# A selective-scan layer on one core: four of every sixteen output products gathered by accumulating transfers

**Profiler page.** How to read it: one execution, slowest core, us unless ns; L and a number is a source line. 1 busy time by engine, 2 the same in 40 slices (tenths; PEclk the granted TensorE clock), 3 DMA queues, 4 the chain that set the end, 5 groups by cost and what they waited for, 6 DMA issues and landing times. The chain is left out here.

```text
span 26729.1 us, 210573 instructions
## 1 busy us (share of the span) xinstructions
PE 23698.6 (89%) x62228; PEld 10828.6 (41%) x62228; DVE 22926.2 (86%) x19937; ACT 13469.1 (50%) x26394; POOL 16813.9 (63%) x9347
## 2 busy tenths in 40 slices
PE   4999999999999999999999998888888888888888
PEld 2444444444444444444444444333333333333333
DVE  7998999899989998989999988788788878887888
ACT  3666666666666666666666665333233323332332
POOL 3777777777777777777777776444444444444444
PEclk9999999999999999999999999999999999999999
DMA  3222222222222222222222222000000000000000
GB/s 141 80 79 78 79 80 78 79 81 80 78 79 80 79 79 79 80 79 79 79 80 79 78 79 74 22 25 22 24 23 25 25 22 22 25 25 22 22 25 24
DMA packets 475004, 1597.76 MB, mean 60 GB/s; under 512 B 37904, under 2 KB 237968, under 8 KB 338688
## 3 DMA queue, kind: packets, MB, share of 16 engines
q1 hardware_dynamic: 473856, 1584.29, 16.7%
HBM read 1445.74 MB, written 138.41 MB: 59 GB/s over the span
## 5 line engine op out<-in xcount | busy, mean ns | idle before, releaser
L518 POOL TENSOR_TENSOR hc<-hh,c_wide 128x1024 f32<-128x1024 f32 x4096 | 9642.2, 2358 | 3957.8 <-DVE hh L768 3956.3
L768 DVE TENSOR_TENSOR_SCAN hh<-dA_ps,hh 128x1024 f32<-128x1024 f32 x4096 | 9350.2, 2283 | 275.1 <-ACT dA_ps L563 275.1
L853 PE MATMUL y_ps<-hc,ident 128*128 128x512 f32 x16384 | 7883.8, 604 | 0.0
L563 ACT ACTIVATE dA_ps<-delta,decay 128x511 f32<-128x511 f32 x8192 | 5316.3, 681 | 1801.9 <-DVE hh L768 1797.2
L759 DVE TENSOR_TENSOR hh<-du,B_ps 128x1022 f32<-128x1022 f32 x4096 | 4928.8, 1203 | 741.6 <-PE B_ps L843 637.1
L853 PEld LDWEIGHTS y_ps<-hc,ident 128*128 128x128 f32 x16384 | 3167.6, 194 | 2991.4 <-issue 2687.5
L1473 POOL TENSOR_TENSOR q_old<-q_old,src 128x1024 f32<-128x1024 f32 x384 | 1020.9, 2659 | 2565.9 <-DVE q_old L1543 2565.9
L1680 PE MATMUL work_a<-sn,taps 128*128 128x508 f32 (+2 forms) x4608 | 2081.9, 592 | 157.5 <-ACT ot L1379 157.5
L843 PE MATMUL B_ps<-bc,select 96*128 96x512 bf16 x4096 | 1593.9, 389 | 563.5 <-DVE hh L759 550.4
L1680 PE MATMUL work_b<-sn,taps 128*128 128x508 f32 (+2 forms) x4608 | 2009.9, 589 | 41.0 <-issue 29.8
L886 PE MATMUL G<-xi,conv_of 128*128 128x512 f32 x4096 | 1925.3, 592 | 3.0 <-ACT xs L607 2.3
(11 more groups left out here) (200 smaller groups left out, 36349.7 us busy)
## 6 DMA issues: line engine op xcount, KB each, us to landing
c_wide<-c_dram SPq DMA_DIRECT2D x1024, 1024.0 KB, 4.6
xh<-x_dram SPq DMA_DIRECT2D x240, 384.0 KB, 4.9
stat_x<-in_x SPq DMA_DIRECT2D x32, 2048.0 KB, 7.4
xt<-in_x SPq DMA_DIRECT2D x128, 512.0 KB, 5.7
xr<-in_x SPq DMA_DIRECT2D x128, 512.0 KB, 5.7
x_dram<-x SPq DMA_DIRECT2D x128, 512.0 KB, 6.7
xres<-x_dram SPq DMA_DIRECT2D x128, 512.0 KB, 5.8
out<-ot SPq DMA_DIRECT2D x128, 512.0 KB, 3.5
```

The source lines that it names most:

```text
L518: tt(hc[:, v % HC], hh[:, v % HH], c_wide[:, v // CG % 2, v % CG].unsqueeze(1).broadcast_to([P, MH, T]), ALU.mult).then_inc(hC_done.sem, 1)
L563: last = nc.scalar.activation(dA_ps[:, v % 2, k, 1:T], delta[:, t % 2, m, 1:T], ACT.Exp, scale=decay[:, m, n:n + 1])
L768: nc.vector.tensor_tensor_scan(states, dA_ps[:, v % 2].rearrange("p k t -> p (k t)"), states, 0.0, ALU.mult, ALU.add).then_inc(scan_done.s ...
L853: last = nc.tensor.matmul(y_ps[:, k], ident[:], hc[:, v % HC, k], start=(n == 0), stop=(n == N - 1))
```

**Old kernel.**

| | us |
|---|---|
| median of 3 runs | 26727.42 (26726.87 to 26733.95) |
| the profiled execution's own time | 26730.99 |
| its span | 26729.1 |
| TensorE busy in the span | 23698.6 (89%) |
| VectorE busy | 22926.2 (86%) |
| GpSimd busy | 16813.9 (63%) |
| ScalarE busy | 13469.1 (50%) |

**Computes.**

```python
dA = jnp.exp(d_t[..., None] * A)
h = dA * h + (d_t * u_t)[..., None] * B_t[:, None, :]
y = jnp.einsum('bdn,bn->bd', h, C_t)
```

**Modification.** Of each 16 states, those with n = 3, 6, 9 and 12 are no longer added to y_ps one by one. The product of state 3 is written straight to a tile y_apart (one per half); those of 6, 9 and 12 go to hc as before, and GpSimd then issues a DMA that adds the hc tile (128 x 1024 float32, 512 KB) into y_apart. Each of these transfers waits for the one before. TensorE adds y_apart to y_ps once, with the product of state 15. Waits for free buffers follow.

```diff
--- before.py
+++ after.py
@@ -242,6 +242,8 @@
     NU = 2 * N
     CG = 4
     HH, HC = 6, 4
+    APART = (3, 6, 9, 12)
+    ADDS = len(APART) - 1
 
     xt = sb("xt", [P, Q, C])
     gy = sb("gy", [P, Q, C])
@@ -272,6 +274,7 @@
 
     hh = sb("hh", [P, HH, MH, T])
     hc = sb("hc", [P, HC, MH, T])
+    y_apart = sb("y_apart", [P, 2, MH, T])
 
     xr = sb("xr", [P, Q, C])
     z2 = sb("z2", [P, Q, C])
@@ -324,6 +327,7 @@
     carried = signal("carried", 2)
     first_done = signal("first_done", 2)
     c_stored = signal("c_stored", 16)
+    apart_added = ctx.enter_context(nc.semaphore("apart_added"))
     c_loaded = [ctx.enter_context(nc.semaphore(f"c_loaded{i}")) for i in range(2)]
     dA_ready = signal("dA_ready", NU)
     first_put = signal("first_put", NU)
@@ -382,6 +386,16 @@
             for s in range(NU):
                 yield g, s, g * NU + s
 
+    def is_apart(v):
+
+        return v % N in APART
+
+    def wait_added(eng, v):
+
+        k = v // N * ADDS + APART.index(v % N)
+        if k:
+            eng.wait_ge(apart_added, 16 * k)
+
     @block.sync
     def _(sp):
         def load_x(t):
@@ -514,9 +528,29 @@
             wait_unit(pool, scan_done, v)
             if v % CG == 0:
                 pool.wait_ge(c_loaded[v // CG % 2], 16 * (v // CG // 2 + 1))
-            wait_unit(pool, y_acc, v - HC)
-            tt(hc[:, v % HC], hh[:, v % HH],
+            t, i, h, n, half = place(v)
+            if n == APART[0]:
+                wait_unit(pool, y_acc, v - NU + N - 1 - n)
+                out = y_apart[:, h]
+            else:
+                if v >= HC and is_apart(v - HC) and (v - HC) % N != APART[0]:
+                    wait_added(pool, v - HC)
+                elif v >= HC and not is_apart(v - HC):
+                    wait_unit(pool, y_acc, v - HC)
+                elif v >= 2 * HC:
+                    wait_unit(pool, y_acc, v - 2 * HC)
+                out = hc[:, v % HC]
+            tt(out, hh[:, v % HH],
                c_wide[:, v // CG % 2, v % CG].unsqueeze(1).broadcast_to([P, MH, T]), ALU.mult).then_inc(hC_done.sem, 1)
+            if n in APART[1:]:
+                wait_unit(pool, hC_done, v)
+                if n == APART[1]:
+                    wait_unit(pool, hC_done, v - n + APART[0])
+                    if v >= N:
+                        wait_added(pool, v - n + APART[-1] - N)
+                else:
+                    wait_added(pool, v - 3)
+                pool.dma_start(y_apart[:, h], hc[:, v % HC], accum_op=ALU.add).then_inc(apart_added, 16)
 
         for g, s, v in slots():
             f, u = g + 1, g - 1
@@ -849,9 +883,13 @@
             elif n == 0:
                 wait(pe, y_evac, t - 1, KD)
             wait_unit(pe, hC_done, v)
+            if n == N - 1:
+                wait_added(pe, v - n + APART[-1])
+                for k in range(MH):
+                    nc.tensor.matmul(y_ps[:, k], ident[:], y_apart[:, h, k], start=False, stop=False)
             for k in range(MH):
                 last = nc.tensor.matmul(y_ps[:, k], ident[:], hc[:, v % HC, k], start=(n == 0), stop=(n == N - 1))
-            last.then_inc(y_acc.sem, 1)
+            last.then_inc(y_acc.sem, 2 if n - 1 in APART else 1)
 
         def front_T(t, k):
             if k == 0:
@@ -1011,7 +1049,7 @@
             if is_chunk(g) and v + 2 < NG * NU:
                 spread_B(v + 2)
             y = v - 3
-            turn = y >= 0 and y < NG * NU
+            turn = y >= 0 and y < NG * NU and not is_apart(y)
             if turn and y % N:
                 add_y(y)
             stage(g, s)
```

**Effect.** Change in run time: +1.1%.

The kernel became slower: 27,018 us, the median of 4 runs (27,013 to 27,025), against 26,731 us before (26,727 to 26,734). The ratio is 1.0108, with a 95% interval of 1.009 to 1.0125. That is 288 us more, while TensorE has 3,072 matmul records fewer in the whole program (62,228 before, 59,156 after).

What follows compares the result with a forecast made beforehand. TensorE and VectorE were taken to bind the first layer in turns through the single B_ps tile. VectorE's waits shrinking by 570 us, less 100 us for GpSimd, gave 26,260 us, between 25,820 and 26,820.

Steps and rivals of the forecast that it cites:

- VectorE's work stays and only its waits can shrink: First layer: VectorE's waits for B_ps, y_ps and dA, 189 us in 2000, shrink by 70, or 570 us over the layer.
- TensorE loses 11.6 us of work a chunk: First layer: three of sixteen y additions leave TensorE, at 1.93 us each; 1,480 us in all.
- 50 of the 78.5 us in 2000 that VectorE waits for B_ps would go: Slots 6 to 12 and 28 to 31: TensorE catches up in heavy stages; the rest of the wait hangs on ScalarE.
- 20 of the 34.2 us that it waits for dA would go: Chunk's boundary: ScalarE gets its last gate earlier, so VectorE waits some 20 us less in 2000.
- the added sum, right before VectorE's read, would be offset by TensorE's shorter lag: Twice a chunk: the added sum, 1.93 us, offsets the shorter lag, so the y_ps wait of 76.4 us gains little.
- GpSimd might cost 100 us: Six transfer issues a chunk, three in slots 22 to 28 where GpSimd has extra work; some 100 us taken off.
- late transfers were the strongest way to a slower kernel: Transfers hold GpSimd 3 us or more, or land after 12 us; hc late, TensorE waits; about 27,100 us.

**Why the prediction was wrong.**

The forecast was 26,260 us, between 25,820 and 26,820, from the thought that TensorE's missing additions shorten VectorE's waits by some 570 us, less 100 us for GpSimd. The kernel took 27,018 us.

**The main cause is TensorE's own new order, and not the transfers.** With TensorE's matmuls placed as after the change and no transfer at all, the kernel took 27,030 us; with the transfers and TensorE's order of before, 26,741 us, against 26,733 us for the kernel before, run beside it. Two things in that order cost the time.

1. **The granted clock.** In slots 22 and 25 of each chunk TensorE had little else to do than the addition that was taken out. In the chunk that was read its clock is at half, 1.2 in place of 2.4 GHz, from slot 23 to slot 27 (0.53 on average over 22 us), where it was full before the change. In all 2778 us passed at half clock in the first 16,400 us, 563 before. Two matmuls of zeros a chunk in slots 22 and 25 brought that down to 386 us and the kernel from 27,018 to 26,435 us: more work, less time. In the 16 us ahead of the fall TensorE was idle in pieces of 1.25 us at most and busy for 12.55 us in all (13.08 us in the same place before the change). These figures alone do not say when the clock falls: in the kernel in which only the gathered sum was moved one unit forward, TensorE was busy for the same 12.55 us there, and the clock stayed full for some 4 us longer and then fell for 3.4 us instead of 20.5.

   The Trainium skill bears on this in "TensorE: Matmul & The Clock Gate", section "A second HAM failure mode: psum-queue depth-cycling": there too, frequent short idle times between groups of matmuls make the clock swing between its two levels. This case's trace agrees: each idle time was short, and the clock swung about once more a chunk, with 271 half-clock stretches in the first 16,400 us against 125.

2. **The second sum ahead of VectorE's read.** The gathered tile was added in the same unit as the last product, which VectorE waits for in its fixed order. In slot 2 that was right behind a wait of 3.09 us for ScalarE, where TensorE runs at half clock: the gathered tile took 2.92 us (1.88 at full clock) and the last product 1.88, where the one addition had taken 3.32 us before the change. VectorE's wait for y_ps grew from 2.50 to 4.44 us there and from 1.96 to 2.55 us in slot 18. With that sum moved one unit forward, the kernel took 26,409 us; with the matmuls of zeros as well, 26,082 us.

Taking away either alone brought the kernel into the range that was forecast (26,435 and 26,409 us); together they are worth 937 us.

Point by point:

- **That VectorE's work stays and only its waits can shrink, by some 70 us in 2000, or 570 us in all: right, but not reached by this change.** With both costs taken away, by a kernel that is not the one forecast, the three waits came to 126 us in 2000 (189 before), and the time to 26,082 us, 647 us (2.4%) under the kernel before it ran beside (26,729 us). That the sum is near the forecast is partly luck: 37 us went from the wait for B_ps, 16 from that for y_ps and 10 from that for dA, where 50, none and 20 had been expected.
- **That TensorE loses 11.6 us of work a chunk, 1,480 us in all: wrong, and this is the first step that failed.** Each addition was priced at the 1.93 us that it took before, and the work that is left at the speed that it had. TensorE's busy time fell by 123 us (23,698.6 to 23,575.9 us), as what is left takes longer at half clock. With the sum moved and the clock held by the zeros it fell by 1,416 us, the 483 us of the zeros left out, so the price was near for a steady clock. The profile's clock of 0.98 was taken as a property of the kernel and not of the work that was to be taken out.
- **That 50 of the 78.5 us in 2000 that VectorE waits for B_ps would go, as TensorE catches up behind its heavy stages: wrong as it ran.** It was 77.1 us. In slots 8 to 12 it did go, 2.28 to 0.50 us in the chunk that was read, and came back in slots 26 and 29, behind half-clock work. With the clock held by the matmuls of zeros it was 39.4 us: 39 of the 50 us went, so the estimate was somewhat high, but of the right kind for a steady clock.
- **That 20 of the 34.2 us that it waits for dA would go, at the chunk's boundary: wrong.** It was 44.8 us. At the boundary of the chunk that was read it did fall, from 1.89 to 1.24 us, but a wait of 1.66 us in slot 27 came in, behind half-clock work too; with the clock held it was 24.0 us in 2000, half of the gain expected.
- **That the added sum, right before VectorE's read, would be offset by TensorE's shorter lag, so that the y_ps wait stays near 76.4 us: wrong, and the second step that failed.** It was 109.1 us, and still 99.8 us with the clock held by the matmuls of zeros; with the sum one unit earlier and no zeros it was 58.8 us. In slot 2 the sum stood where VectorE waits for TensorE, and TensorE had just waited for ScalarE (3.09 us, 3.08 before the change), so it had no lag there to make up. This term alone, 32.7 us in 2000, is 267 us over a layer of some 16,300 us, about the size of the whole loss; but the loss is a balance, since the clock took the other gains.
- **That GpSimd might cost 100 us, and that late transfers were the strongest way to a slower kernel: wrong.** The time named for that way, 27,100 us, was near the outcome by luck, as its mechanism did not occur. An issue held GpSimd for 0.89 us, a transfer landed in 4.6 us, and a kernel with these transfers and TensorE's order of before took 0.03% longer (from 0.06% less to 0.13% more).

What stays open: what exactly makes the clock fall in slot 23 and how long it stays low, and with it why moving the sum by one unit also cut the half-clock time from 2778 to 1601 us. The chunk got shorter and TensorE's idle times shifted, but nothing was run to tell which of it did that.

**What to carry to other kernels.**

In this kernel, work that was taken from TensorE was worth its time only where TensorE was late and its clock stayed. Look at where in the period the removed instructions stand: here the places next to heavy stages paid, and those in a light stretch cost a stretch at half clock, until they were filled with matmuls of zeros. Taking the additions only from other places, and leaving these full, is the plainer remedy, but it was not run. And a sum that is gathered for later is better added into a hole that TensorE has anyway, ahead of the unit whose result another engine waits for: moving it there took 609 us off the changed kernel.

**What the runs showed of the hardware that was not expected.**

- Matmuls that add zeros made the kernel faster by 583 us (27,018 to 26,435 us), as they kept TensorE nearly always at full clock (386 us at half clock in place of 2778).
- Accumulating transfers from SBUF to SBUF, 768 of 512 KB, landed in 4.6 us (median), as long as the 1024 KB transfers that load C from HBM beside them, and raised the DMA share from 0.22 to 0.36 without slowing VectorE, TensorE or the kernel (ratio 1.0003).
